# Decoder layer: where the expert weights are split, and the form of the normalisation

**Profiler page.** The page is one execution under the profiler, slowest core; times in us unless marked ns, Lnnn a source line. Parts: engine busy times, 40 slices in busy tenths (PEclk is TensorE's granted clock), DMA queues, the critical chain, the costliest instruction groups (busy, mean ns, idle before and its releaser), DMA issues.

```text
span 276.5 us, 5995 instructions
## 1 busy us (share of the span) xinstructions
PE 255.8 (92%) x1920; PEld 203.9 (74%) x1920; DVE 202.8 (73%) x563; ACT 215.9 (78%) x572; POOL 142.3 (51%) x137
## 2 busy tenths in 40 slices
PE   6989999999999999999897689999998999999991
PEld 5579998788888877777574454768886888788860
DVE  2698737778888889998999984588994556855534
ACT  8571660889999998999998777788897887698861
POOL 5009001500111149763655005388998998699982
PEclk9999999999999999999999979999999999999996
DMA  6709320396732325866660002976691896597201
GB/s 127 179 16 410 108 85 0 98 229 224 234 113 77 85 76 120 187 171 174 171 172 21 1 2 81 233 184 189 166 222 33 194 247 170 147 233 205 63 0 38
DMA packets 52259, 37.94 MB, mean 137 GB/s; under 512 B 15810, under 2 KB 43140, under 8 KB 52228
## 3 DMA queue, kind: packets, MB, share of 16 engines
q1 hardware_dynamic: 52228, 37.57, 51.7%
HBM read 30.48 MB, written 7.08 MB: 136 GB/s over the span
## 4 chain that ended last, share of the span: by engine, by line
PE 66%; DVE 12%; POOL 5%; SPq 5%; issue 4%; DMA 4%; ACT 2%; DVEq 0%; POOLq 0%; ACTq 0%
PE bank L746 27%; PE bank L728 10%; PE bank L763 5%; PE bank L781 5%; PE bank L791 3%; POOL unit_lo L646 3%; PE bank L769 3%; DVE neg_max L1250 3%; SPq L463 2%; PE bank L674 2%; DMA qc_dram<-q_lo 2%; PE bank L880 2%; SPq L459 2%; PE bank L669 1%; PE bank L681 1%
## 5 line engine op out<-in xcount | busy, mean ns | idle before, releaser
L646 POOL TENSOR_TENSOR unit_lo<-unit,unit_hi 128x512 fp32r<-128x512 f32 x68 | 86.6, 1293 | 31.4 <-ACT unit_hi L1098 30.4
L1006 ACT ACTIVATE probs<-bank,neg_max 128x128 f32<-128x128 f32 x224 | 64.2, 397 | 4.0 <-DVE neg_max L1250 3.8
L1381 DVE SCALAR_TENSOR_TENSOR scaled<-bank,roots 128x512 f32<-128x512 f32 x64 | 43.7, 686 | 27.1 <-PE bank L746 22.8
L1097 ACT ACTIVATE unit<-scaled 128x512 f32<-128x512 f32 x68 | 42.9, 630 | 17.3 <-DVE scaled L1381 15.6
L1250 DVE TENSOR_REDUCE neg_max<-bank 128x4 f32<-128x512 f32 x56 | 38.3, 684 | 10.4 <-PE bank L769 9.6
L781 PE MATMUL bank<-ident,probs 128*128 128x128 f32 x256 | 39.5, 277 | 3.1 <-ACT probs L1006 3.1
L1098 ACT ACTIVATE unit_hi<-scaled 128x512 fp32r<-128x512 f32 x68 | 41.9, 617 | 0.0
L781 PEld LDWEIGHTS bank<-ident,probs 128*128 128x128 f32 x256 | 30.3, 142 | 8.7 <-ACT probs L1006 5.7
L769 PE MATMUL bank<-k_bd,q_stk 128*128 128x512 f32 x64 | 34.0, 532 | 0.0
L728 PE MATMUL bank<-spread,rel_t 128*128 128x128 f32 x256 | 28.9, 275 | 0.0
L728 PEld LDWEIGHTS bank<-spread,rel_t 128*128 128x128 f32 x256 | 28.7, 192 | 0.1
(11 more groups left out here) (214 smaller groups left out, 481.9 us busy)
## 6 DMA issues: line engine op xcount, KB each, us to landing
roots<-root_dram SPq DMA_DIRECT2D x60, 256.0 KB, 4.7
q_stk<-q_dram SPq DMA_DIRECT2D x16, 128.0 KB, 3.1
k_bd<-k_dram SPq DMA_DIRECT2D x32, 64.0 KB, 2.4
incoming<-in_L_ffn_up_w SPq DMA_DIRECT2D x4, 512.0 KB, 4.5
q_stk<-qc_dram SPq DMA_DIRECT2D x16, 128.0 KB, 3.3
k_bd<-kc_dram SPq DMA_DIRECT2D x32, 64.0 KB, 2.6
incoming<-in_L_ffn_down_w SPq DMA_DIRECT2D x4, 512.0 KB, 4.3
k_dram<-k_hi SPq DMA_DIRECT2D x2, 512.0 KB, 3.4
```

The source lines that it names most:

```text
L646: nc.gpsimd.tensor_tensor(unit_lo[:, k % R], unit[:, k % 3], unit_hi[:, k % R], ALU.subtract).then_inc(lo_ready, 1)
L1006: last = nc.scalar.activation(probs[:, U % 3, h4 * L:(h4 + 1) * L], ps[BS[U % 3]][:, h4 * L:(h4 + 1) * L], ACT.Exp, bias=neg_max[:, U % 4, ...
L1097: nc.scalar.activation(unit[:, k % 3], scaled[:, k % 3], ACT.Square)
L1381: ins = nc.vector.scalar_tensor_tensor(scaled[:, k % 3], h, 0.0, roots[:, n % ROOT_RING, c % ROOTS], ALU.max, ALU.mult)
```

**Starting point.**

| | before |
|---|---|
| median of 3 runs | 278.6 us (278.17 to 279.26) |
| the profiled execution's own time | 278.31 us |
| its span in the profile | 276.5 us |
| TensorE busy | 255.8 us (92%) |
| ScalarE busy | 215.9 us (78%) |
| VectorE busy | 202.8 us (73%) |
| GpSimd busy | 142.3 us (51%) |
| chain that ended last | TensorE 66%, VectorE 12%, GpSimd 5%, the SyncE queue 5%, DMA 4% |

**Computes.**

```python
x = _layernorm(x + attn(x, qkv_w, qkv_b, proj_w, proj_b, rel_emb))   # logits + relative positions
x = _layernorm(x + xattn(x, ctx, ctx, wq, wk, wv, wo))               # causal
# experts: top 4 of 8 groups, then top 8 experts, weights c from sigmoid scores
routed = sum over e of c[:, e] * (relu(xf @ up_w[e])**2 @ down_w[e])
shared = relu(xf @ shared_up_w)**2 @ shared_down_w
x = _layernorm(x + routed + shared)
```

**Change tried.** One tile `w_parts`, with the eight pieces in order and high and low part side by side, takes the place of `w_hi` and `w_lo`; `pos` is ordered by sequence, then head. One sequence of `pos` and one piece are both 8 KB per partition, so piece B lies where sequence B's positions lay. GpSimd splits piece B in the loop's iteration B once sequence B has its scores, and the query parts of sequence b in iteration b + 3 instead of b + 5. SyncE loads piece B - 2 right after gather B, ahead of the stores of the query parts. The normalisation of the tokens reads its factor as a broadcast tensor operand in place of a scalar operand. The routing is not changed.

```diff
+def expert_weights(w_parts, way, c):
+    per_piece = 2 * NPAIR // NB
+    cols = slice(c % per_piece * 128, (c % per_piece + 1) * 128)
+    return [w_parts[:, way * NB // 2 + c // per_piece, part, cols] for part in range(2)]
...
-        w_hi = sb("w_hi", [128, 2, E * IM], F32R)
-        w_lo = sb("w_lo", [128, 2, E * IM], F32R)
+        w_parts = sb("w_parts", [128, NB, 2, 2 * E * IM // NB], F32R)
...
+        def pos_rows(n):
+            return pos[:, :, 4 * n:4 * n + 4].rearrange("p (b h) i -> p h b i", h=H)
...
                 gather(B)
+                if 2 <= B - 2 < NB:
+                    load_piece(B - 2)
...
                     keep(qc_dram, (0,), q_hi, cols, qc_kept[b % 2])
                     keep(qc_dram, (1,), q_lo, cols, qc_kept[b % 2])
-                if 2 <= B - 7 < NB:
-                    load_piece(B - 7)
...
             for B in range(2 * NB):
-                if 0 <= B - 5 < NB:
-                    b = B - 5
+                if 0 <= B - 3 < NB:
+                    b = B - 3
...
-                if B >= NB:
-                    b = B - NB
-                    if b == 0:
-                        pool.wait_ge(ld["sup"], 16)
-                        pool.wait_ge(ld["sdn"], 16)
-                        pool.wait_ge(scores_ready, NU)
-                        pool.wait_ge(kc_kept, 16 * REPS)
-                        nc.gpsimd.tensor_copy(sh_hi[:, :, :], shared[:, :, :]).then_inc(shared_high, 1)
-                        pool.wait_ge(shared_high, 1)
-                        nc.gpsimd.tensor_tensor(sh_lo[:, :, :], shared[:, :, :], sh_hi[:, :, :], ALU.subtract)
-                    way, cols = piece(b)
-                    pool.wait_ge(ld[f"piece{b % 2}"], 16 * (b // 2 + 1))
-                    nc.gpsimd.tensor_copy(w_hi[:, way, cols], incoming[:, b % 2]).then_inc(w_high, 1)
-                    pool.wait_ge(w_high, b + 1)
-                    nc.gpsimd.tensor_tensor(w_lo[:, way, cols], incoming[:, b % 2], w_hi[:, way, cols],
+                if B == 0:
+                    pool.wait_ge(ld["sup"], 16)
+                    pool.wait_ge(ld["sdn"], 16)
+                    nc.gpsimd.tensor_copy(sh_hi[:, :, :], shared[:, :, :]).then_inc(shared_high, 1)
+                    pool.wait_ge(shared_high, 1)
+                    nc.gpsimd.tensor_tensor(sh_lo[:, :, :], shared[:, :, :], sh_hi[:, :, :], ALU.subtract)
+                if B < NB:
+                    pool.wait_ge(ld[f"piece{B % 2}"], 16 * (B // 2 + 1))
+                    pool.wait_ge(scores_ready, NG * (B + 1))
+                    nc.gpsimd.tensor_copy(w_parts[:, B, 0], incoming[:, B % 2]).then_inc(w_high, 1)
+                    pool.wait_ge(w_high, B + 1)
+                    nc.gpsimd.tensor_tensor(w_parts[:, B, 1], incoming[:, B % 2], w_parts[:, B, 0],
                                             ALU.subtract).then_inc(w_split, 1)
...
-                        row = head_of(g, h4) * NB + b
+                        row = b * H + head_of(g, h4)
...
-                    nc.scalar.copy(pos[:, :, 4 * n:4 * n + 4],
-                                   done(f"bias{n}").rearrange("p (i r) -> p r i", i=4)).then_inc(out_a, 1)
+                    nc.scalar.copy(pos_rows(n), done(f"bias{n}").rearrange("p (i h b) -> p h b i", i=4, h=H))\
+                        .then_inc(out_a, 1)
...
-                nc.vector.tensor_scalar(dst, res[:, B % 2, :], moments[:, B % 2, 0:1], rstd[:, B % 2, :],
-                                        ALU.subtract, ALU.mult).then_inc(x_norm, 1)
+                nc.vector.scalar_tensor_tensor(dst, res[:, B % 2, :], moments[:, B % 2, 0:1],
+                                               rstd[:, B % 2, :].broadcast_to([128, D]),
+                                               ALU.subtract, ALU.mult).then_inc(x_norm, 1)
```

More of the change, by code:

```diff
@@ L865, in expert_up @@
                 if c >= 0:
-                    w = [t[:, 0, c * 128:(c + 1) * 128] for t in (w_hi, w_lo)]
+                    w = expert_weights(w_parts, 0, c)
                 else:
@@ L890, in expert_down @@
                 if c >= 0:
-                    w = [t[:, 1, c * 128:(c + 1) * 128] for t in (w_hi, w_lo)]
+                    w = expert_weights(w_parts, 1, c)
                 else:
@@ L1215, in bias_out @@
             def bias_out(n):
-                nc.vector.tensor_tensor(pos[:, :, 4 * n:4 * n + 4], done(f"bias{n}").rearrange("p (i r) -> p r i", i=4),
-                                        rel_mask[:, 4 * n:4 * n + 4].unsqueeze(1).broadcast_to([128, H * NB, 4]),
-                                        ALU.add).then_inc(out_v, 1)
+                nc.vector.tensor_tensor(pos_rows(n), done(f"bias{n}").rearrange("p (i h b) -> p h b i", i=4, h=H),
+                                        rel_mask[:, 4 * n:4 * n + 4].unsqueeze(1).unsqueeze(1)
+                                        .broadcast_to([128, H, NB, 4]), ALU.add).then_inc(out_v, 1)
             dve.wait_ge(out_a, out_count("q0", False))
```

**Outcome.** Change in run time: +0.67%.

| | before | after |
|---|---|---|
| median | 278.38 us (277.95 to 279.26, 4 runs) | 280.83 us (280.28 to 281.29, 4 runs) |
| ratio to before | | 1.0067, 95% interval 1.0037 to 1.0096 |
| the profiled execution's own time | 278.31 us | 280.65 us |
| its span in the profile | 276.5 us | 278.9 us |
| VectorE, ScalarE, GpSimd busy | 202.8, 215.9, 142.3 us | 203.8, 216.0, 142.4 us |

The kernel became 0.7% slower. The engines have the same amount of work; what changed is who waits for whom. The sixteen normalisations (eight sequences of self attention, eight of cross attention) are good milestones. The table gives the time between their starts in the VectorE timeline, and from the last start to the end of the span.

What follows compares the result with a forecast made beforehand. Cross attention's first half was bound by waits through the load queue with little engine room, and VectorE carried the chain after 133 us. 1.5 + 1.2 + 0.7 + 0.5 - 0.5 = 3.4 us off 278.6: 275.2 us, range 272.2 to 278.4.

Steps and rivals of the forecast that it cites:

- The broadcast form should spare the normalisation the delay: Self attention: the normalisation would escape delay by GpSimd's splitting, which has room there; 0.5 us charged against the gain.
- The change takes the weight pieces out of the load queue: First half of cross attention: the next gather starts near 100 us; 1.5 us allowed, as VectorE and ScalarE are busy.
- the first routing addition: VectorE's routing after 133 us: with no split left in cross attention, 1.2 us back from an addition taking 1.56 us.
- 0.7 in later routing: VectorE's routing after the first addition: about 0.7 us back with no split left in cross attention.
- 0.5 in normalisations: Cross attention on VectorE: normalisations take 487 ns beside GpSimd's subtractions, 336 ns without; some 0.5 us back.
- The bias write costs nothing: The bias write changes strides, not elements, so no time was charged.
- the experts gain nothing: Expert stage: weights were split long before the experts need them, so no gain.
- The strongest way to the other side: Self attention's ScalarE slows 4% over 47 us, cross attention returns under 1 us: near 279.8 us; no chance of its own.

**Why the prediction was wrong.**

A gain of 3.4 us was forecast; the kernel lost 2.45 us (278.38 to 280.83). **The main cause is that the weight splits, moved into self attention, run on GpSimd just when VectorE has to normalise.** The normalisation waits until the GpSimd operation ends (up to 1.48 us in place of 0.34), TensorE's work on the next units stands behind it, and self attention takes 2.10 us more (37.20 against 35.10 us between the first and the sixth normalisation). Three normalisations there waited, 2.08 us together. With the splits held back until after the normalisation, self attention took 35.12 us, with the same loads and splits in it. With the weight loads put behind the stores of the query parts, holding the splits back as well brought the time from 1.0047 to 0.9974 of the kernel before, with intervals that do not touch.

- *"The broadcast form should spare the normalisation the delay; I charge 0.5 us."* This is the step that failed. The form with a broadcast operand waits as the scalar form does: 1.48 us behind a subtraction of 2.36 us, and 2.24 us with the scalar form put back. The trace of before held the warning: what made the mean 487 ns was one normalisation of 0.93 us among four, which ended 0.08 us behind a GpSimd subtraction. The change took these operations to a stage where TensorE carried the chain and was busy all of the time (48.00 us from 52 to 100 us), with the normalisation's transpose in its line. The cost was 2.1 us in place of 0.5. Its size is in part luck, as it depends on where a normalisation meets a split: in three other kernels with the splits left in this place self attention took 0.9, 1.2 and 2.9 us more than before.
- *The change takes the weight pieces out of the load queue, worth 1.5 us in cross attention.* The wait for GpSimd's split left the queue, as forecast, and after the change the chain from 98 to 132 us holds no piece of the queue. But there was less to win: the forecast read 7.0 us a sequence from the queue's chain, while between the normalisations a sequence took 6.3 us (25.34 us for four). With loads behind the stores and the splits out of the way the four took 24.70 us, so some 0.6 us was there and not 1.5. After the change they took 25.54 us, with one normalisation that waited 0.98 us for a split. The change also put the last loads ahead of the stores of the query parts, and gathers waited 14.2 us for these stores, 4.5 us before. That wait lay off the chain in this execution; with self attention on time again it came onto the chain, and the four sequences took 27.19 and 25.82 us in two kernels.
- *VectorE gets back 1.2 us in the first routing addition, 0.7 in later routing, 0.5 in normalisations.* The mechanism was right for the addition, which had waited for a GpSimd subtraction and fell from 1.56 to 0.22 us. The size was less than half of the 2.4 us: 1.08 us between the 10th and the 14th normalisation. The later routing had hardly been waiting: three of its operations took 0.14 us less each after the change, and its reciprocal took 0.95 us in both kernels. The normalisations gave nothing: one in the first half of cross attention waited before (0.93 us), and one waits after (1.32 us).
- *The bias write costs nothing; the experts gain nothing.* No cost shows in the writes, 586 ns on ScalarE and 692 ns on VectorE (median) in both kernels. From the last normalisation to the end it is 96.19 us before and 96.39 after.
- *The strongest way to the other side was named as ScalarE slowed by 4% in self attention, ending near 279.8 us.* The way was right in its sign and wrong in its cause: from 70 to 90 us ScalarE was busy 17.09 of 20 us, less than before (18.18), its exponentials took 378 ns on average (379 before), and it waited for what came late.
- *Not foreseen: 1.3 us at the change to the experts.* TensorE's clock falls to half where it waits for the routing. In the traced execution of the kernel before the low stretch ended at about 162 us, ahead of TensorE's work on the chain; after the change it ran to about 168 us and lay over that work. With unread matmuls in the idle stretches the clock stayed at full speed and this stage took 17.31 us (18.55 with the change, 17.24 before). That the change moved the dip is not shown. With the splits held back the dip lay ahead of the work again and the stage took 17.33 us, and with the loads moved as well it took 18.55. The kernel before varies too: of its 70 runs beside the experiments, 49 had a mean granted clock of at most 0.980 and took 279.4 us on average, and the other 21, like the traced one (0.984), had a higher clock and took 278.0 us. So part of the 1.3 us may be the luck of the two executions that were traced.

The sum by rows of the two traces: +2.10 in self attention, +0.20 - 1.08 in cross attention, +1.31 at the change of stage, +0.20 behind it, -0.33 ahead of the first normalisation: +2.4 us.

The two waits can hide each other. With the splits held back alone the median was 1.0028 of before (0.9984 to 1.0073), and one trace of it lost 27.19 - 25.34 = 1.9 us in cross attention to the stores behind the loads; with the loads moved behind the stores alone it was 1.0047 (1.0018 to 1.0077). Only with both edits was the ratio under 1, and its interval ends there (0.9974, 0.9948 to 1.0000).

**What to carry to other kernels.**

A stage whose GpSimd is idle is not free for its work: look first which VectorE operations of that stage would start during it, whether they wait for whole GpSimd operations, and what stands in order behind them. A mean that is above another may be one long wait among short operations, so look at the single instances. Moving a large load ahead of a small store in one queue moved the store's landing too, so look who waits for the small one. When one edit removes a wait and the time stays, test the second edit together with the first before the first is given up.

**What the runs showed of the hardware.**

- A VectorE normalisation of 128x128 with its inputs in SBUF takes 0.34 us in either form. Where it met a running GpSimd split it ended behind it: 0.08 us behind in the scalar form (85.50 us), 0.14 to 0.16 us behind with the broadcast operand (83.67 us and three more). VectorE's maxima, which read PSUM, kept their time beside the same GpSimd work: 688 ns before and 687 after in self attention.
- Two stores of 64 KB landed in 3.3 and 3.7 us (median) when issued behind a load of 512 KB on the same queue, and in 1.9 and 1.7 us when issued ahead of it. The Trainium skill, "DMA: Bandwidth & Descriptors", section "Queues, rings and completion order", says that each DMA engine takes the descriptors of one ring in order; the trace agrees.
- TensorE's clock dips to 1.2 GHz around the wait for routing in the traces of both kernels, for about 3.4 us before and 6.8 us after. What it costs depends on what it lies over: the stage took 17.24 us with the dip over a wait, 18.55 us with the dip over the work behind it, and 17.31 us with no dip.
